# Two heads on the partition halves, scores copied ahead, and group 0's decay numbers moved from SBUF straight to their operands

## What was changed

Partitions of the exponent tiles become (head of a pair of heads, place s) and their columns (sequence b, pair of heads, place l). So the decay matmul of a unit becomes two of 64 output partitions each, the x projection has 64 moving columns where it had 128 and twice as many matmuls, and z, the sum of squares and the output projection use weights of 64 rows or columns. The scores must stand on both partition halves: for group 0 DVE writes them there in four operations, for later groups one DVE operation writes them once and four DMAs copy them; the projections and scores of groups 1 to 3 are made about three to four units earlier. The addition of two squares on DVE goes. Group 0's decay numbers go by DMA from the SBUF tiles of their three parts to the operands, each as it is made; the stores to DRAM for groups 1 to 3 come behind them. In the opening, the first distance matmul, the normalising of group 3, copies of z and the last two z products are put in another order, and a table of ScalarE is preloaded.

```diff
@@ sync queue, one call
                 rows_of_x(0)
-                keep_decays(sp, "M", c)
-                sp.wait_ge(sg("decay_frames"), 128)
-                sp.wait_ge(sg("stored_M"), (c + 1) * 48)
-                decay_rows(sp, 0, 0, "M")
...
-                    decay_cols(sp, 0, 0, "M", (0,))
-                sp.wait_ge(sg("stored_C"), (c + 1) * 48)
-                decay_rows(sp, 0, 1, "C")
                 if groups > 1:
                     rows_of_x(1)
+                for part, step in enumerate(STEPS):
+                    sp.wait_ge(sg(f"{step}_M"), c + 1)
+                    first_rows(sp, c, 0, "M", part)
+                    if c != OWN_CALL:
+                        first_cols(sp, c, 0, "M", part, "first_distance", (0,))
...
+                for part, step in enumerate(STEPS):
+                    sp.wait_ge(sg(f"{step}_C"), c + 1)
+                    first_rows(sp, c, 1, "C", part)
+                if groups > 1:
+                    keep_decays(sp, "M", c)
...
                     rows_of_decay(1)
...
                 for g in range(2, groups):
                     rows_of_x(g)
+                    if c != OWN_CALL:
+                        spread_scores(g - 1)
                     rows_of_decay(g)
+                if groups > 1 and c != OWN_CALL:
+                    spread_scores(groups - 1)
@@ new helpers
+        def first_rows(eng, c, k, name, part):
+            at = 32 * k + 6 + 8 * part
+            eng.dma_start(LHS[k][0][at:at + 8, :], SPLIT[name][part][0:32, :]).then_inc(sg(FIRST_OF[k]), 16)
+                def spread_scores(g):
+                    sp.wait_ge(sg("gm_ready"), c * NGROUP + g + 1)
...
+                    for b in range(NB):
+                        for hh in range(2):
+                            sp.dma_start(GM[g % 2][64 * hh:64 * hh + 64, BANK * b:BANK * b + BANK],
+                                         GM_OF_B[64 * b:64 * b + 64, :]).then_inc(sg(f"gm_spread{g % 2}"), 16)
@@ x projection
-                                last = mm(bank[3][64 * b:64 * b + 64, 128 * j:128 * j + 128],
-                                          XS[(k // 2) % 2][b][:, PADL * q + at:PADL * q + at + L], w, start=False,
-                                          stop=(at == 1), tile_position=(0, 64 * b), skip_group_check=True)
+                                for hh in range(2):
+                                    h, to = slice(64 * hh, 64 * hh + 64), 128 * j + 64 * b
+                                    last = mm(bank[3][h, to:to + 64],
+                                              XS[(k // 2) % 2][b][:, PADL * q + at:PADL * q + at + L], w[:, h],
+                                              start=False, stop=(at == 1), tile_position=(0, 64 * hh),
+                                              skip_group_check=True)
@@ decay matmul
-                    return mm(bank[u % 3], LHS[k][r][:, 2 * a:2 * a + 128], cols, start=(k == 0), stop=(k == 1),
-                              skip_group_check=True)
+                    for hh in range(2):
+                        last = mm(bank[u % 3][64 * hh:64 * hh + 64, :], pair_rows(LHS[k][r], u % 8, hh), cols, start=(k == 0),
+                                  stop=(k == 1), tile_position=(0, 64 * hh), skip_group_check=True)
+                    return last
@@ z, sum of squares, output
-                    mm(bank[z_banks[i]], W(f"wz{i % 2}"), xn_group(i // 2), start=True, stop=True).then_inc(
-                        sg("z_psum"), 1)
+                    at = 64 * (i % 2)
+                    mm(bank[z_banks[i]], W("wz")[at:at + 64, :], xn_group(i // 2)[at:at + 64], start=True, stop=True,
+                       tile_position=(at, 0), skip_group_check=True).then_inc(sg("z_psum"), 1)
...
-                    for hd in range(2):
-                        last = mm(bank[out_bank(g, groups)], wog[hd], Z2[:, TOK * hd + BANK * g:TOK * hd + BANK * g + BANK],
-                                  start=(hd == 0), stop=(hd == 1))
+                    for b in range(NB):
+                        last = of_sequence(bank[out_bank(g, groups)], b, wog, Z2[:, TOK * b + BANK * g:TOK * b + BANK * g + BANK])
@@ before the first unit
-                keep_clock(12 if c == OWN_CALL else 4, 2)
-                scores(0)
+                if c == OWN_CALL:
+                    keep_clock(12, 2)
+                    scores(0)
+                else:
+                    distance(0)
+                    scores(0)
+                    for i in range(6, 2 * groups):
+                        z(i)
@@ GpSimd queue
-                keep_decays(pool, "G", c)
-                keep_decays(pool, "C", c)
...
+                for part, step in enumerate(STEPS):
...
+                        pool.wait_ge(sg(f"{step}_M"), c + 1)
+                        first_cols(pool, c, 0, "M", part, "distance_cols_by_pool", (1,))
+                        pool.wait_ge(sg(f"{step}_G"), c + 1)
+                    first_cols(pool, c, 1, "G", part, "log_cols_by_pool")
+                if groups > 1:
+                    keep_decays(pool, "G", c)
+                    keep_decays(pool, "C", c)
@@ DVE
-                def join_squares(g):
-                    dve.wait_ge(sg("gated_squared"), past("gated_squared", c) + g + 1)
-                    one, two = squares[g % 2]
-                    v.tensor_tensor(one, one, two, ALU.add).then_inc(sg("squares_joined"), 1)
```

More of the change, by code:

```diff
@@ L219, in program @@
         TX, TBC = SQ[:, 0:512], SQ[:, 512:1024]
-        GM = [SQ[:, 1024 + 512 * i:1536 + 512 * i] for i in range(2)]
+        GM = [sb(f"pair_scores{i}", 2 * BANK) for i in range(2)]
+        GM_OF_B = SQ[:, 1024:1536]
         MM = [SQ[:, 2048 + 512 * i:2560 + 512 * i] for i in range(3)]
@@ L263, in folded @@
             wbc = [FW[:, 256 + 128 * t:384 + 128 * t] for t in range(2)]
-            wog = [FW[:, 512 + 128 * h:640 + 128 * h] for h in range(2)]
+            wog = FW[:, 512:576]
             return wx, wbc, wog, FW[:, 768:1280], small[:, 56 + c % 2:57 + c % 2]
@@ L324, in program, with bc_at, scores_ready @@
         FIRST = -9
+        def bc_at(tau, step, groups):
+            for g in range(1, groups):
+                if tau == (8 * g - 11 if g > 1 else -1) + step:
+                    return g
+            return None
+        def scores_ready(eng, c, g):
+            if g == 0 or c >= OWN_CALL:
+                eng.wait_ge(sg("gm_ready"), c * NGROUP + g + 1)
+            else:
+                eng.wait_ge(sg(f"gm_spread{g % 2}"), (2 * c + g // 2 + 1 if g % 2 else c + 1) * 64)
+        STEPS = ("high", "mid", "split")
         def keep_decays(eng, name, c):
-            for part, step in enumerate(("high", "mid", "split")):
+            for part, step in enumerate(STEPS):
                 eng.wait_ge(sg(f"{step}_{name}"), c + 1)
@@ L337, in decay_rows @@
         def decay_rows(eng, g, k, name):
[L339 to L349, removed]
-                    sg(done or f"{PARTS_OF[k]}{g % 2}"), 16)
@@ L352, in own_cols @@
[L352 to L358, removed]
-                    sg(done or f"{PARTS_OF[k]}{g % 2}"), 16)
+            rows = kept[NAMES.index(name), g].rearrange("j (r x) n -> (j r) (x n)", x=4)
@@ new lines, in decay_rows, with decay_cols @@
+            eng.dma_start(LHS[k][g % 2][32 * k + 6:32 * k + 30, :], rows).then_inc(sg(f"{PARTS_OF[k]}{g % 2}"), 16)
+        def decay_cols(eng, g, k, name, heads=range(2), done=None):
+            for hh in heads:
+                at = 32 * k + 3 * hh
+                cols = kept[NAMES.index(name), g].rearrange("j (t h) n -> h j t n", h=2)[hh]
+                eng.dma_start(RHS[k][g % 2][at:at + 3, :].rearrange("j (t n) -> j t n", t=16), cols).then_inc(
+                    sg(done or f"{PARTS_OF[k]}{g % 2}"), 16)
@@ new lines, in own_cols, with own_places @@
+        def own_cols(eng, g, k, heads=range(2), done=None):
+            for hh in heads:
+                at = 32 * k + 3 * hh
+                cols = kept_own[k, :, g].rearrange("j (t h) n -> h j t n", h=2)[hh]
+                eng.dma_start(own_places(RHS[k][g % 2][at:at + 3, :]), cols).then_inc(
+                    sg(done or f"{PARTS_OF[k]}{g % 2}"), 16)
+        def own_places(t):
+            return t.rearrange("p (t n) -> p t n", t=16)[:, :, 0:64]
+        FIRST_OF = ("first_distance", "first_logs")
@@ new lines, in program, with first_cols @@
+        FIRST_BY_POOL = ("distance_cols_by_pool", "log_cols_by_pool")
+        def first_rows(eng, c, k, name, part):
+            at = 32 * k + 6 + 8 * part
+            eng.dma_start(LHS[k][0][at:at + 8, :], SPLIT[name][part][0:32, :]).then_inc(sg(FIRST_OF[k]), 16)
+        def first_cols(eng, c, k, name, part, done, heads=range(2)):
+            for hh in heads:
+                at = 32 * k + 3 * hh + part
+                place, cols = RHS[k][0][at:at + 1, :], SPLIT[name][part][hh:32:2, :]
+                if c == OWN_CALL:
+                    place = own_places(place)
+                    cols = SPLIT["G"][part][hh:32:2, 64 * k:64 * k + 64]
```

(88 more changed lines are left out.)

232 lines of the change are left out of this document (125 added, 107 removed).

## The program it belongs to

```python
def _ssd(xh, dt, A, Bm, Cm):
    cum = jnp.cumsum(dt * A, axis=1)
    diff = cum[:, :, None, :] - cum[:, None, :, :]
    mask = jnp.tril(...)
    decay = jnp.where(mask[None, :, :, None], jnp.exp(diff), 0.0)
    scores = jnp.einsum('bln,bsn->bls', Cm, Bm)[..., None] * decay * dt[:, None, :, :]
    return jnp.einsum('blsh,bshp->blhp', scores, xh)

def _mamba2(x, Win, Wconv, bconv, dt_bias, A_log, D, gn_w, Wout):
    ...                                   # z, xBC, dt = x @ Win, split
    xBC = silu(causal_conv(xBC, Wconv, bconv))        # xh: 8 heads of 16, B and C: 16 each
    dt = softplus(dt + dt_bias)
    y = _ssd(xh, dt, A, Bm, Cm) + rev(_ssd(rev(xh), rev(dt), A, rev(Bm), rev(Cm)))
    y = y + D[None, None, :, None] * xh
    y = _rmsnorm(y.reshape(b, l, DIN) * silu(z), gn_w)
    return y @ Wout

xt = xt + _mamba2(_rmsnorm(xt, norm_w), ...)          # 64 sequences of 64 tokens, 64 channels
```

## Baseline

| what | value |
|---|---|
| three runs | 1118.7, 1120.94, 1157.92 us; median 1120.94 us |
| profiled execution | span 1117.7 us on core 7, the slowest (1107.7 to 1117.7 us), within 0.3% of the median time |
| TensorE matmul / VectorE / ScalarE / GpSimd busy | 876.7 / 822.8 / 743.7 / 575.1 us |
| chain that ended last, by engine | PE 34%, DVE 17%, POOL 15%, ACT 14%, issue 13%, DMA 5% |
| group costs (us busy) | x projection L870 135.2 and its weight loads 108.5; y L956 94.0; bf16 decay matmuls L904 78.0 in their largest group (200 of them) |
| DMA issue to landing, SBUF to SBUF (work<-XP) | 2.5 us median |
| DMA issue to landing, SBUF to DRAM (decays_kept<-extra, GpSimd's queue) | 3.0 us median |
| one call's end to the next call's end, in the chain of waits | 584.85 to 684.21 us |
| in the end of the call at 580 to 584 us, chain | half sums L997 1.13 and 0.86 us, half outputs L1009 0.86 and 0.88 us |

### Profiler output for the unedited kernel

How to read it: one execution, slowest core, us unless ns; L and a number is a source line. 1 busy time by engine, 2 the same in 40 slices (tenths; PEclk the granted TensorE clock), 3 DMA queues, 4 the chain that set the end, 5 groups by cost and what they waited for, 6 DMA issues and landing times.

```text
span 1117.7 us, 26106 instructions; the slowest of 8 cores (1107.7 to 1117.7 us)
## 1 busy us (share of the span) xinstructions
PE 876.7 (78%) x10458; PEld 444.8 (40%) x10458; DVE 822.8 (74%) x1281; ACT 743.7 (67%) x1286; POOL 575.1 (51%) x487
## 2 busy tenths in 40 slices
PE   2516676776675589989988998898799889987976
PEld 2302221222211245445544555454355545444643
DVE  2363999999996568766876787787678668765765
ACT  1027787788752658856875886787568768854455
POOL 0001777778887037726742872675167438703123
PEclk9997888889987689999999999999899999997999
DMA  8003544555551553025103402510250043015111
GB/s 267 0 1 48 61 59 65 70 75 76 69 73 18 179 105 65 3 62 107 30 6 96 95 5 54 113 33 3 67 112 18 29 95 75 3 52 105 27 24 30
DMA packets 115553, 69.13 MB, mean 62 GB/s; under 512 B 91161, under 2 KB 96065, under 8 KB 114408
## 3 DMA queue, kind: packets, MB, share of 16 engines
q1 hardware_dynamic: 110920, 64.10, 29.7%
q0 software_dynamic: 4512, 3.36, 1.3%
HBM read 22.62 MB, written 4.44 MB: 24 GB/s over the span
## 4 chain that ended last, share of the span: by engine, by line
PE 34%; DVE 17%; POOL 15%; ACT 14%; issue 13%; DMA 5%; SPq 1%; POOLq 0%; ACTq 0%; DVEq 0%
POOL Z L1594 11%; PE bank L870 8%; PE bank L904 5%; PE bank L956 3%; PE bank L884 3%; PE bank L986 2%; PE bank L974 2%; DMA decays_kept<-extra 2%; DMA SS<-decays_kept 1%; DVE O L2104 1%; ACT bank L1383 1%; PE bank L828 1%; PE bank L997 1%; DVE XP L1940 1%; ACT bank L1490 1%
## 5 line engine op out<-in xcount | busy, mean ns | idle before, releaser
L1874 DVE TENSOR_TENSOR_SCAN Z<-SS,bank 128x512 f32<-128x512 f32 x128 | 154.2, 1206 | 0.0
L1594 POOL TENSOR_TENSOR Z<-Z,folded_weights 128x512 f32<-128x512 f32 x96 | 127.3, 1332 | 48.9 <-DVE Z L1874 48.9
L870 PE MATMUL bank<-folded_weights,work 128*64 128x128 f32 x1856 | 135.2, 293 | 5.6 <-ACT bank L1383 3.3
L1320 ACT ACTIVATE SS<-extra,small 128x504 f32<-128x504 f32 x128 | 90.3, 714 | 52.3 <-DVE Z L1874 49.2
L870 PEld LDWEIGHTS bank<-folded_weights,work 128*64 128x64 f32 x1856 | 108.5, 145 | 36.5 <-issue 32.4
L1648 POOL TENSOR_TENSOR SQ<-SQ,folded_weights 128x512 f32<-128x512 f32 x68 | 85.8, 1271 | 69.8 <-DVE SQ L2215 68.8
L2031 DVE SCALAR_TENSOR_TENSOR work<-SQ,bank 64x512 f32<-64x512 f32 x116 | 79.5, 685 | 46.7 <-ACT SQ L1415 45.2
L1654 POOL TENSOR_TENSOR SQ<-O,SQ 128x512 f32<-128x512 f32 x74 | 97.0, 1314 | 23.6 <-ACT O L1499 22.4
L333 POOL DMA_DIRECT2D decays_kept<-extra x45 | 30.1, 674 | 133.7 <-ACT extra L1373 119.7
L956 PE MATMUL bank<-SQ,work 128*32 128x64 f32 x3200 | 94.0, 223 | 0.3
L756 PE MATMUL bank<-SS,channel_groups 128*128 128x512 f32 x128 | 77.8, 696 | 20.6 <-DVE Z L1874 18.5
(11 more groups left out here) (323 smaller groups left out, 2040.5 us busy)
## 6 DMA issues: line engine op xcount, KB each, us to landing
work<-XP SPq DMA_DIRECT2D x116, 134.0 KB, 2.5
extra<-SQ SPq DMA_DIRECT2D x32, 256.0 KB, 4.8
extra<-work SPq DMA_DIRECT2D x32, 256.0 KB, 5.2
Y<-Y SPq DMA_DIRECT2D x28, 256.0 KB, 4.1
block_weights<-callw SPq DMA_DIRECT2D x8, 735.0 KB, 4.4
decays_kept<-extra POOLq DMA_DIRECT2D x39, 64.0 KB, 3.0
work<-decays_kept SPq DMA_DIRECT2D x88, 24.0 KB
SS<-dec_rhs SPq DMA_DIRECT2D x2, 1024.0 KB, 6.9
```

The source lines that it names most:

```text
L870: last = mm(bank[3][64 * b:64 * b + 64, 128 * j:128 * j + 128], XS[(k // 2) % 2][b][:, PADL * q + at:PADL * q + at + L], w, start=False, s ...
L1320: A(dA[te % 3][:, :, 1:L], dt_wide[te // 2 % 4].rearrange("p (s l) -> p s l", l=L)[:, :, 1:L], ACT.Exp, scale=negA[:, te % S1:te % S1 + 1] ...
L1594: g.tensor_tensor(hc[t_ % 11], hs[t_ % 4], c_rep[k % 2][t_ % 2], ALU.mult).then_inc(sg("s1_hc"), 1)
L1874: v.tensor_tensor_scan(hs[t_ % 4], decay1[t_ % 3], weighed(t_), 0.0, ALU.mult, ALU.add).then_inc(sg("s1_h"), 1)
```

## Timing with the edit

The changed kernel takes 1146.17 us (median of 4 runs, 1143.47 to 1156.86). The profiled execution spans 1142.2 us on core 5, and the other cores are within 6 us of it. In a few runs one die had a lower clock and took longer; the ratios leave such slow runs out, but the changed kernel's 1156.86 us, with 0.86 granted on one die where 0.91 is usual, stays in.

A forecast was written before the change was run, and what follows sets the result against it. TensorE was taken to set the pace in the units and a DRAM load to release the opening's first distance matmul. 1121 - 40 (openings) - 9 (call ends) = 1072, with 10 given back 1082 us; range 1050 to 1120.

The forecast's parts named there:

- TensorE's work in the units hardly changes, and neither does its time: A call's 32 units: dearer x projection and halved decay products offset by overlapping output products, so no time change was counted.
- 59.8 us busy in 63: A call's 32 units: TensorE is busy 59.8 of 63 us and so sets the pace.
- The copies of scores are made units ahead and should stay off the path: The units: DMA copies of scores were expected to delay nothing; no time was counted for them.
- The opening loses 5 us a call, 40 us: Opening of a call: direct transfer instead of store and load through DRAM takes 5 us off each of eight openings, 40 us.
- the 10 us that the prediction gave back: Allowance of 10 us added to the sum for queues of small DMAs and DVE's four operations on the first scores.
- The row that the prediction rested on: Opening: first distance matmul starts at 608.1 us, released last by a DRAM load; last bf16 part made at 602.0 us.
- The end of a call loses 1.5 us: End of a call: four half products, 3.7 us in the chain, lose about 1.5 us, 9 us over six calls.
- The rival that was named: Units: decay halves overlap only half, 13 us a call, plus 5 for weight loads, about 1150 us; no chance of its own.

## Looking back

### Why the prediction was wrong

**The outcome and its main cause.** 1082 us was predicted, 1146.17 us measured, 2.3% slower than before. The main cause is the early place of the work for the next groups (the projection of B and C, the gate and the scores), which moved ahead by two units for group 1 and by four for groups 2 and 3, to make room for the copying of scores by DMA. With the copies taken out (all units then read group 0's scores) that place alone decides between 1143.96 us and 1102.41 us: 40 us by the ratios, of which 33 us come from group 1's work being moved ahead by two units (1135.76 us with that alone). With the copies in, the old place is worse still, 1177.8 us, with DVE waiting 81.4 us for copied scores.

**"TensorE's work in the units hardly changes, and neither does its time": wrong in its second half, and this is the step that failed most.** The work was sized rightly: in one call the x projection took 17.7 us where it took 16.4 (1 us more was estimated), a halved distance product 0.03 us more than a whole one (0.05 estimated), two output products together 2.2 us where they took 4.0 (4 us off was estimated for a whole call with a late sum of squares), and matmul time from the units to the call's end even fell by 1.0 us. But from the exponential of unit 0 to that of unit 31 a call went from 65.6 to 70.8 us, 31 us over six calls. The prediction read "59.8 us busy in 63" as a stage that only TensorE's load can lengthen. TensorE starts its matmuls in the order of the program, and only three PSUM banks carry units. A block of 3.2 us without a product for a unit, put at the time when two units are under way, empties ScalarE and DVE (waits of 2.8 and 1.8 us). In that call the units then run 5.4 us late at unit 11 and are still 4.9 us late at unit 31: the stage does not win it back. The Trainium skill states the order as well, in "TensorE: Matmul & The Clock Gate", section "The mechanism" of Part 3: matmuls start and end strictly first in, first out. The timeline agrees: after a unit's log product at 716.77 us the projection starts at 717.12, the x projection at 718.99, and the next product of a unit only at 719.98.

**"The copies of scores are made units ahead and should stay off the path": true of the copies, wrong as a reason to leave them out of the sum.** DVE waits 9.9 us for them in six calls, and taking them out gave 2 us in the medians, less than the intervals tell apart. Their price is the lead that they need, and with it the early place of the work ahead of them. That shift was part of the change, and no term of the sum was given to it.

**"The opening loses 5 us a call, 40 us": wrong.** From the end of a call to the exponential of the next unit 0 it took 26.6 us, before 26.2. The transfer itself did nearly what was said. In the third call the first distance product comes 19.3 us after the end of the call before where it came 23.2 us after it, and with the way through DRAM put back the kernel takes 1174.38 us, 26 us more by the ratios. But it was then followed by other work. Timeline of the changed kernel, third call:

```profile
607.75 0.64 PE L995 MATMUL bank<-SS,work 128*64 128x512 bf16 x2 [1.45 <-DMA SS<-extra]
...
608.58 1.97 PE L985 MATMUL bank<-extra,work 32*64 32x64 f32 x32 [0.18 <-DVE extra L2151]
...
610.48 2.08 PE L938 MATMUL bank<-XP,block_weights 64*128 64x512 f32 x4
610.60 2.80 DVE L2161 TENSOR_TENSOR pair_scores<-bank,constants 64x512 f32<-64x512 f32 x4 [0.66 <-PE bank L985]
...
612.59 1.09 ACT L1468 ACTIVATE Z<-bank 128x512 f32<-128x512 f32 x2 [4.76 <-PE bank L938]
613.56 0.61 ACT L1590 ACTIVATE bank<-bank 128x512 f32<-128x512 f32 x1
```

The scores and the last z products stand behind the distance product, ScalarE waits 4.8 us for that z before its first absolute value, and DVE writes the first scores in 2.8 us where it took 0.7. Of the 40 us nothing came, and the 10 us that the prediction gave back for small DMAs and for DVE's operations were far too few. In the kernel before, the same work stood ahead of the distance product (third call):

```profile
604.67 2.07 ACT L1369 ACTIVATE Z<-bank 128x512 f32<-128x512 f32 x4
...
605.74 1.15 PE L895 MATMUL bank<-extra,work 32*64 32x64 f32 x32
...
607.13 0.69 DVE L2058 TENSOR_TENSOR SQ<-bank,constants 128x512 f32<-128x512 f32 x1
...
608.10 0.59 PE L904 MATMUL bank<-SS,work 128*128 128x512 bf16 x2 [1.22 <-DMA SS<-decays_kept]
...
608.52 0.58 ACT L1490 ACTIVATE bank<-bank 128x512 f32<-128x512 f32 x1 [1.78 <-PE bank L904]
```

The row that the prediction rested on so held the bound already: the first distance product had an idle time of only 1.2 us before it that ended with the load. The gap from the last bf16 part to that product was 6 us long, but scores, z copies and their products filled it. What a faster transfer can win in such a place is the idle time, 1 to 2 us a call, unless the work in the gap goes too.

**"The end of a call loses 1.5 us": right.** From the exponential of unit 31 to the end of the call it went from 9.2 to 7.6 us.

**The rival that was named** (halved products that overlap only in part, and more weight loads, 1150 us) came near the measured time by the wrong way: a pair takes 0.43 us against 0.40 us, and a kernel with all the halved matmuls, but without the copies and with the next groups' work at its old place, took 1102.41 us. Its sum was wrong too: 1121 less 49 and six times 13 us more is 1150 us, and the 5 us a call for weight loads that it names would make 1180.

**Open.** What the opening lost beside the direct transfer was not shared out: the order, DVE's three more operations and the lower clock told of below all stand in it. The clock is part of it: the third call's opening took 26.6 us at a mean clock of 0.85 (before 25.1 at 0.99), but the fourth's 23.0 us at 0.93 (before 23.9 at 1.00). Moving the two z products forward alone gave 1143.3 us, no difference that the intervals tell. How the early place's cost divides between projection, gate and scores is open, as is a place between the old and the early one. That DVE should write the scores of all groups itself, at the old place and without copies, was not tried.

### What to carry to other kernels

Work for a later group that is put into an in-order queue has to be priced by what it holds up at that point, not by its busy time: here the costly place was the start of a pipelined stage, when few items are in flight. If a new copy needs a lead, the lead is part of its price. And a wait that a faster transfer removes is worth the idle time that it ends, not the distance from the producer to the consumer, since other work usually stands in between.

### What the runs showed of the hardware

TensorE's granted clock fell to half in the openings of the changed kernel. Windows of the third call, before and then after (window | us, then busy us of PE, PEld, DVE, ACT, POOL with instruction counts, granted clock, DMA share, GB/s):

```profile
604.00:609.00 5.00, 3.34 (x40) 1.52 (x38) 3.43 (x5) 3.22 (x7) 1.49 (x3) 1.00 0.38 76
```

```profile
608.00:613.00 5.00, 4.82 (x40) 2.42 (x38) 4.25 (x7) 0.41 (x1) 3.11 (x5) 0.50 0.39 82
```

At 0.50, which is 1.2 of 2.4 GHz, the 32 matmuls of the first scores took 1.97 us and the z products 2.08 us; in the next call, at the full clock, they took 1.15 and 1.13 us. Ahead of the fall TensorE was busy for 4.2 of 6 us (602 to 608 us), where the kernel before was busy for 5.5 of 6 (598 to 604 us); the change had also taken out four filler products there. The kernel before has a fall as well, but later and shorter: to half from 609.6 to 613.0 us, as its units begin. The kernel with the old place and no copies has a mean clock of 0.905 too, against 0.93 before, and is still the fastest, so the clock is not the main cause.

What it costs at the start of the units can be read within each kernel, over the calls of all eight cores. With half the clock for the first 5 us, unit 2 comes 2.4 to 2.6 us later than with the full clock (5.6 against 3.0 us after unit 0 in the kernel before, 7.2 against 4.8 in the changed one, 5.2 against 2.7 with the old place and no copies). The mean clock of those 5 us is 0.75, 0.73 and 0.69 in these kernels, so it does not set them apart.

DVE's products of two SBUF operands took far longer while GpSimd worked. The changed kernel, fourth call:

```profile
727.78 1.55 DVE L1820 TENSOR_TENSOR folded_weights<-block_weights 128x128 f32<-128x128 f32 x2
727.89 1.29 POOL L1761 TENSOR_TENSOR SQ<-SQ,folded_weights 128x512 f32<-128x512 f32 x1
```

The kernel without copies and with the old place:

```profile
707.66 0.48 DVE L1813 TENSOR_TENSOR folded_weights<-block_weights 128x128 f32<-128x128 f32 x2
```

Both fold the same two pieces of weights, in 1.55 us beside a GpSimd operation and in 0.48 us in a pause of GpSimd's (707.69 to 708.62 us). In the 1.55 us the first product took 0.28 us and the second 1.35, to 0.15 us after the GpSimd operation's end. The Trainium skill, "SBUF — State Buffer", section "SBUF: two separate sides", has DVE operations with two SBUF inputs and GpSimd operations that read SBUF share one pair of ports that one of them holds for a whole instruction; these rows agree. In each kernel with group 1's work early such a product takes 1.35 us once in each of calls 0 to 5; with it at the old place none takes over 0.94 us there. What that adds to the cost of the early place was not measured.
